# A state-space layer and a product-key expert layer on 8 cores: ScalarE's last-cycle order, weight loads in slices, new homes for a chunk and for residual tiles, one selection

## The chip, the cores and the metric

The kernel runs on the 8 cores of one Trainium2 chip, the same program on each, with no exchange between them. Every core computes 2048 of the 16384 tokens. The time is the device time of the slowest core, in microseconds. A core has TensorE (PE: matrix products; PEld is its weight load), VectorE (DVE), ScalarE (ACT), GpSimd (POOL) and SyncE (SP), each with its own in-order stream of instructions, and 16 DMA engines that all of them share. Engines wait for each other by semaphores.

## The reference, cut to what matters

```python
# layer 1, per sequence of 4096 tokens, 1024 features
a = -softplus(A_diag);  x_t = a * x_{t-1} + u_t @ Bmat.T;  y = x @ Cmat.T + u @ Dmat.T
act = gelu(y);  n = layernorm(act, eps) * gamma + beta     # clamped to +-1e6
x1 = layernorm(u + n)
# layer 2: dense and experts
q = x1 @ W_q.T;  sim = q . keys          # 2 x 4 heads x 64 keys
top 8 of the 8 x 8 sums of the two top-8 lists -> 8 of 64 x 64 = 4096 experts per head
w = silu((x1 . down_embed[e]) * softmax(scores));  experts = sum_e w * up_embed[e]
dense = silu(x1 @ W_up.T) @ W_down.T
out = layernorm(x1 + dense + experts)
```

## The kernel before

**First part, about 0 to 330 us.** A core has its own 2048 tokens as four chunks of 512 (`u_own`) and the 2048 before them (`u_pre`), of which it needs only the last state. TensorE multiplies each chunk by `bmt`, VectorE runs the recurrence over it (`dve_scan`), and for each of 16 token tiles of 128 (`NT`) TensorE makes y in two halves (`pe_y_half`), ScalarE the gelu (`act_gelu`), GpSimd the small statistics (`pool_first`, `pool_second`, one column each), VectorE the first norm with the residual (`dve_norm`: its last step adds `utk`, the tile of u loaded by SP), ScalarE the second norm in bf16 (`act_norm`), TensorE its transpose (`pe_tr`), ScalarE its copy (`act_trev`), TensorE the similarities (`pe_sims`), VectorE the top-8 and the differences (`dve_c1`), ScalarE the exponentials (`act_exp`), VectorE the scaling (`dve_c2`). SP stores the transposed tile (`store_x1t`) and the per-tile gate vectors (`store_xy`) to HBM. These steps of one tile are spread over up to five turns of the loop over tiles, the order being written out by hand for each engine. All 16 x1 tiles stay in SBUF as float32 (`acc`, 4 KB per partition each, 0 to 64 KB).

**Second part, 16 cycles of about 56 us.** `NR` = 4 ranges of 1024 experts (and of 1024 rows of W_up), times four chunks of 512 tokens: cycle n has range n // 4 and chunk n % 4. In a cycle TensorE does for four token tiles x1 @ down_embed (`pe_g`, into two banks), then the eight output halves of the cycle before (`pe_out`: dense and expert products), then eight blocks of W_up (`pe_up`, in three banks in turn, so block i waits for ScalarE's `act_h` of block i - 3). ScalarE copies the `pe_g` products (`act_gev`), makes the gates' silu over 4096 elements (`act_silu`) and the silu of the W_up blocks (`act_h`). VectorE makes the gate arguments of each token tile q: `dve_select` (is this key pair in the top 8), `dve_first`, `dve_second`, `dve_arg`, each over 4096 elements, then `dve_sum` behind the silu; and it adds the outputs to `acc` (`dve_acc`). SP transposes the summed gates by DMA (`transpose_gates`) for `pe_out` and loads the next gate vectors (`load_xy`). In the last range the finished tiles get their last norm: ScalarE's two sums (`act_stat2`), GpSimd's `pool_small2`, ScalarE's `act_fin`, and the stores.

The weights come from HBM as float32 and are cast to bf16 by GpSimd's DMA queue (`load_half`), in halves of 128 x 4096: `det` (down_embed), `wupt`, `wdnt`, `uem` (up_embed). Each semaphore is one per half and counts 16 per DMA. Their first loads are issued in `pool_all`: `det` at the start, `wupt` in turn 12 ahead of `pool_first(13)`, `wdnt` and `uem` after the last y.

All tiles are places in one arena, by hand: `at(kb, ...)`. The third own chunk (`uT[6]`) has `u_slot[2]` at 56 KB, where `wq` lies until it is folded into `wk` (`s_fold`), so it is issued in turn 2 on GpSimd. The single `utk` is at 176 KB, and SP loads it for tile i after `dve_norm(i - 1)` (`s_ln` counts 4 per tile).

Of the kernel before, what the change touches and what calls it, by code (L numbers as in the profile page):

```python
# [7 lines left out]
F32 = mybir.dt.float32  # L8
# [6 lines left out]
D = 1024  # L15
# [8 lines left out]
NCY = NR * NCH  # L24
EPS = 1e-5
# [7 lines left out]
def build_nc():  # L33
# [53 lines left out]
    u_slot = [at(136, KC * CH, BF16), at(144, KC * CH, BF16), at(56, KC * CH, BF16)]  # L87
# [3 lines left out]
    utk = at(176, D, F32)  # L91
# [48 lines left out]
    s_utk, s_softplus = sem("s_utk"), sem("s_softplus")  # L140
# [67 lines left out]
    def sync_all(sp):  # L208
# [7 lines left out]
        for i in range(NT):  # L216

            if i > 0:
                sp.wait_ge(s_ln, 4 * i)
            sp.dma_start(utk, u_tok[i * 128:(i + 1) * 128, :]).then_inc(s_utk, 16)  # L220
            if i >= 3:
                store_x1t(sp, i - 3)
            if i == 8:

                sp.wait_ge(s_x1st[0], 32)
                sp.wait_ge(s_x1st[1], 32)
                load_x1T(sp, 0)
            if i >= 5:
                store_xy(sp, i - 5)
            if i == 14:  # L230

                sp.wait_ge(s_y, 8)
                load_xy(sp, 0)
                load_xy(sp, 1)
                load_xy(sp, 2)
# [3 lines left out]
        sp.wait_ge(s_y, NT)  # L239
        load_x1T(sp, 1)  # L240
# [21 lines left out]
        sp.wait_ge(s_out_sp, 16 * 6)  # L262

# [40 lines left out]
    def load_half(g, dst, src, r, h, sems):  # L304
        g.dma_start(half(dst, h), src[2 * r + h]).then_inc(sems[h], 16)  # L305

    def pool_all(g):
# [15 lines left out]
        g.dma_start(id_b[:], identm).then_inc(s_id, 16)  # L323
        g.wait_ge(s_u0[0], 1)
# [5 lines left out]
        for i in range(NT):  # L330
            if i == 2:

                g.wait_ge(s_fold, KC)
                load_uT(g, NCH + 2)
# [200 lines left out]
    def pe_g(t, n, tt):  # L535
# [3 lines left out]
        for h in range(2):  # L539
# [4 lines left out]
            if tt == 0 and n % NCH == 0:  # L544
                t.wait_ge(s_wg[h], 16 * (n // NCH + 1))
# [5 lines left out]
    def pe_up(t, n, i):  # L551
        if n % NCH == 0 and i % 4 == 0:
            t.wait_ge(s_wu[i // 4], 16 * (n // NCH + 1))
# [13 lines left out]
    def pe_out(t, n, k):  # L567
# [5 lines left out]
        if n % NCH == 0:  # L573
            t.wait_ge(s_wd[h], 16 * (n // NCH + 1))
            t.wait_ge(s_we[h], 16 * (n // NCH + 1))
# [73 lines left out]
    def act_gelu(sc, i):  # L649
        for h in range(2):  # L650
            if h == 0:
                sc.wait_ge(s_y, i + 1)
            sc.activation(acc[i][:, h * 512:(h + 1) * 512], y_bank(i, h)[:], AF.Gelu,
                          accum_out=st[i % 2][:, h:h + 1]).then_inc(s_gelu, 1)
# [167 lines left out]
    def act_cycle(sc, n):  # L822
# [24 lines left out]
        if last:  # L847
            act_fin(sc, done)
            act_stat2(sc, n - 1, 3)
        for i in range(8):  # L850
            act_h(sc, n, i)
            if i % 2 == 1 and n == 3:
                act_x1(sc, 12 + i // 2)
            if i == 3 and n == 3:
                act_silu(sc, q + 2)
            if i == 5:
# [28 lines left out]
    def dve_norm(v, i):  # L885
# [12 lines left out]
        v.wait_ge(s_utk, 16 * (i + 1))  # L898
        v.scalar_tensor_tensor(z, z, 1.0, utk, ALU.mult, ALU.add, accum_out=s[:, 10:11]).then_inc(s_ln, 1)
# [3 lines left out]
    def dve_c1(v, i):  # L903
        b = 6 * i
        psim = sim_bank(i)
        sx = psim[:, 0:256].rearrange("p (h j) -> p h j", h=HEADS)
# [18 lines left out]
        if i > 0:  # L925
# [4 lines left out]
        v.tensor_tensor(ex[:, 0:256].rearrange("p (h j) -> p h j", h=HEADS), sx,  # L930
                        mxx[:, :, 0:1].to_broadcast([128, HEADS, 64]), ALU.subtract)
        v.tensor_tensor(ex[:, 256:512].rearrange("p (h j) -> p h j", h=HEADS), sy,
                        mxy[:, :, 0:1].to_broadcast([128, HEADS, 64]), ALU.subtract)
# [23 lines left out]
    def dve_select(v, n, tt):  # L957
# [6 lines left out]
        for h in range(HEADS):  # L964
            m = v.tensor_tensor(m5[:, :, h], x2[:, :, h][:, :, None, :].to_broadcast([128, 16, 32, 2]),  # L965
                                th[:, h][:, None].to_broadcast([128, 16, 32, 2]), ALU.is_ge)
        m.then_inc(s_mask, 1)
# [235 lines left out]
```

## Time and profile before

| | us |
|---|---|
| median of 3 runs | 1244.58 (1243.44 to 1248.68) |
| profiled execution, own time | 1244.8 |
| its slowest core (core 5), first to last instruction | 1243.2 |
| spans of the other cores | 1234.7 to 1242.7 |
| TensorE busy | 1168.6 |
| VectorE busy | 1013.0 |
| ScalarE busy | 591.0 |
| GpSimd busy | 173.2 |

Every view is of core 5. A row of the order of time has start, duration, engine, line, operation, output and input, how many instructions were merged, and in brackets how long the engine was idle before and what ended that.
### The profile page before, as it was taken

The numbers are of one execution on the slowest core, as the hardware profiler recorded it, in microseconds if no ns is written. First come the engines' busy times: TensorE is split into PE (matmuls) and PEld (weight loads), VectorE is DVE, ScalarE is ACT, GpSimd is POOL, SyncE is SP. The second block draws the span as 40 slices with busy tenths as digits, with TensorE's granted clock in tenths as the row PEclk, the third lists the DMA queues.
The fourth block names the chain that finished last, engine by engine and source line by source line (L and its number), as shares of the span: only waits on it lengthen the run. The fifth ranks groups of instructions, "written<-read, shape, count | busy, mean of one in ns | idle before, by whom it ended". The sixth has DMA issues, their size and how long they took to land.

```text
span 1243.2 us, 16380 instructions; the slowest of 8 cores (1234.7 to 1243.2 us)
## 1 busy us (share of the span) xinstructions
PE 1168.6 (94%) x5440; PEld 525.1 (42%) x5440; DVE 1013.0 (81%) x1241; ACT 591.0 (48%) x632; POOL 173.2 (14%) x252
## 2 busy tenths in 40 slices
PE   5999899997889999799999999999999999999986
PEld 2444344443333444244444444444444444443433
DVE  2865589979797999979779798979879797978753
ACT  0005377887745363634263434435353445656561
POOL 4003323354000000000000000000000001515240
PEclk9999999998999999899999999999999999999998
DMA  9996524275721226559221527913134783323131
GB/s 151 169 178 119 119 74 131 71 179 149 162 76 34 77 38 141 93 115 165 53 76 35 117 61 138 200 44 85 35 80 90 141 164 86 100 54 93 39 106 68
DMA packets 103906, 127.59 MB, mean 103 GB/s; under 512 B 71568, under 2 KB 71696, under 8 KB 98576
## 3 DMA queue, kind: packets, MB, share of 16 engines
q0 software_dynamic: 9648, 54.17, 23.9%
q1 hardware_dynamic: 94032, 71.86, 23.1%
q8 instruction: 45, 0.74, 0.3%
q10 hardware_dynamic: 144, 0.52, 0.2%
q14 instruction: 37, 0.30, 0.1%
HBM read 141.90 MB, written 16.78 MB: 128 GB/s over the span
## 4 chain that ended last, share of the span: by engine, by line
PE 74%; DVE 8%; issue 7%; ACT 6%; DMA 4%; POOL 1%; DVEq 0%; ACTq 0%; another core or an unknown queue 0%; SPq 0%; POOLq 0%
PE ps L547 15%; PE ps L563 15%; PE ps L586 13%; PE ps L582 13%; PE ps L461 6%; PE ps L483 3%; PE ps L490 3%; PE ps L429 2%; DVE arena L990 2%; ACT arena L716 2%; PE ps L531 2%; DVE arena L982 1%; DMA xy_h<-arena 1%; DVE arena L995 1%; ACT arena L720 1%
## 5 line engine op out<-in xcount | busy, mean ns | idle before, releaser
L716 ACT ACTIVATE arena<-arena 128x4096 bf16<-128x4096 bf16 x64 | 231.4, 3616 | 268.7 <-DVE arena L990 268.5
L586 PE MATMUL ps<-arena 128*128 128x512 bf16 x1024 | 244.4, 382 | 4.9 <-DMA arena<-arena 4.9
L563 PE MATMUL ps<-arena 128*128 128x512 bf16 x1024 | 229.8, 385 | 17.4 <-ACT arena L720 17.4
L582 PE MATMUL ps<-arena 128*128 128x512 bf16 x1024 | 242.9, 380 | 3.1 <-ACT arena L720 3.1
L547 PE MATMUL ps<-arena 128*128 128x512 bf16 x1024 | 232.0, 385 | 11.1 <-ACT arena L712 11.1
L1017 DVE TENSOR_TENSOR arena<-arena,ps 128x512 f32<-128x512 f32 x128 | 87.6, 684 | 93.0 <-PE ps L586 92.4
L563 PEld LDWEIGHTS ps<-arena 128*128 128x128 bf16 x1024 | 100.9, 99 | 143.2 <-issue 27.0
L547 PEld LDWEIGHTS ps<-arena 128*128 128x128 bf16 x1024 | 100.5, 99 | 140.0 <-issue 26.4
L965 DVE TENSOR_TENSOR arena<-arena 128x1024 bf16<-128x1024 uint16 x256 | 159.5, 686 | 0.0
L586 PEld LDWEIGHTS ps<-arena 128*128 128x128 bf16 x1024 | 100.7, 98 | 127.8 <-issue 8.6
L582 PEld LDWEIGHTS ps<-arena 128*128 128x128 bf16 x1024 | 100.4, 98 | 124.8 <-issue 4.7
L975 DVE TENSOR_TENSOR arena<-arena 128x4096 bf16<-128x4096 bf16 x64 | 146.5, 2289 | 4.2 <-DVE arena L965 0.5
L990 DVE TENSOR_TENSOR arena<-arena 128x4096 bf16<-128x4096 bf16 x64 | 146.5, 2289 | 3.2
L982 DVE TENSOR_TENSOR arena<-arena 128x4096 bf16<-128x4096 bf16 x64 | 146.2, 2285 | 0.0
L712 ACT ACTIVATE arena<-ps 128x512 bf16<-128x512 f32 x128 | 75.5, 597 | 106.7 <-PE ps L547 106.6
L720 ACT ACTIVATE arena<-ps 128x512 bf16<-128x512 f32 x128 | 72.4, 593 | 63.5 <-PE ps L563 63.3
L995 DVE TENSOR_TENSOR arena<-arena 128x2048 bf16<-128x2048 bf16 x64 | 78.1, 1220 | 26.3 <-ACT arena L716 26.3
L461 PE MATMUL ps<-arena 128*128 128x512 bf16 x384 | 87.5, 381 | 4.1 <-DMA arena<-u_own 4.1
L875 DVE TENSOR_TENSOR_SCAN arena<-a_fm,arena,ps 128x512 bf16<-128x512 f32 x48 | 61.1, 1278 | 36.9 <-PE ps L461 31.2
L305 POOL DMA_DIRECT2D arena<-det x8 | 4.3, 555 | 442.1 <-PE ps L547 442.1
L483 PE MATMUL ps<-arena 128*128 128x512 bf16 x256 | 61.7, 384 | 0.0
L490 PE MATMUL ps<-arena 128*128 128x512 bf16 x256 | 60.5, 379 | 0.0
(96 smaller groups left out, 837.6 us busy)
## 6 DMA issues: line engine op xcount, KB each, us to landing
arena<-x1t_h SPq DMA_DIRECT2D x16, 1024.0 KB, 6.9
arena<-xy_h SPq DMA_DIRECT2D x64, 256.0 KB, 2.8
arena<-det POOLq DMA_DIRECT2D x8, 1024.0 KB, 14.4
arena<-u_tok SPq DMA_DIRECT2D x16, 512.0 KB, 4.0
arena<-wupt POOLq DMA_DIRECT2D x8, 1024.0 KB, 14.6
arena<-wdnt POOLq DMA_DIRECT2D x8, 1024.0 KB, 11.5
arena<-uem POOLq DMA_DIRECT2D x8, 1024.0 KB, 17.1
out<-arena POOLq DMA_DIRECT2D x10, 512.0 KB, 3.0
```

The source lines that it names most:

```text
L461: m = t.matmul(bank[:], bmt_blk(kc, n), uT[g][:, kc * CH:(kc + 1) * CH], start=(kc == 0), stop=(kc == KC - 1))
L483: t.matmul(bank[:], uT[NCH + c][:, kc * CH + o: kc * CH + o + 128], dmt_s[:, kc * D + h * 512: kc * D + (h + 1) * 512], start=(kc == 0), s ...
L490: m = t.matmul(bank[:], xs[c % 2][:, n * CH + o: n * CH + o + 128], cmt_s[:, n * D + h * 512: n * D + (h + 1) * 512], start=False, stop=(n ...
L547: m = t.matmul(ps[h][:], x1T[n % 2][:, tt * D + kc * 128: tt * D + (kc + 1) * 128], half(wg, h)[:, kc * 512:(kc + 1) * 512], start=(kc == ...
L563: m = t.matmul(up_bank(idx)[:], half(wu, i // 4)[:, kc * 512 + (i % 4) * 128: kc * 512 + (i % 4 + 1) * 128], rhs[:, kc], start=(kc == 0), ...
L582: t.matmul(bank[:], hs[:, ic * CH + tt * 128: ic * CH + (tt + 1) * 128], half(wd, h)[:, ic * 512:(ic + 1) * 512], start=(ic == 0), stop=False)
L586: m = t.matmul(bank[:], sT[(4 * n + tt) % 6][:, ec * 128:(ec + 1) * 128], half(we, h)[:, ec * 512:(ec + 1) * 512], start=False, stop=(ec = ...
L716: sc.activation(mw[q % 2], mw[q % 2], AF.Silu, scale=1.0 / XS).then_inc(s_silu, 1)
L965: m = v.tensor_tensor(m5[:, :, h], x2[:, :, h][:, :, None, :].to_broadcast([128, 16, 32, 2]), th[:, h][:, None].to_broadcast([128, 16, 32, ...
L975: v.tensor_tensor(m4, m4, x2[:, :, None, :].to_broadcast([128, 64, 32, 2]), ALU.mult).then_inc(s_mask, 1)
L982: v.tensor_tensor(m3, m3, y[:, None, :].to_broadcast([128, 16, 256]), ALU.mult).then_inc(s_mask, 1)
L990: v.tensor_tensor(m4, m4, g3[:, :, None, :].to_broadcast([128, 16, HEADS, 64]), ALU.mult).then_inc(s_arg, 1)
```

## The change

1. **ScalarE's order in the last range** (`act_cycle`, n = 13 to 15): `act_fin(done)` and the last `act_stat2` move from ahead of the eight `act_h` to behind the second and the fourth. In cycle 15 alone, the second `act_fin` and the last silu move from behind the sixth `act_h` to behind the eighth.
2. **Weight loads in slices**: `load_half` issues four DMAs of 128 x 1024 in place of one of 128 x 4096. The waits on the four kinds of weights count `16 * PARTS`.
3. **The third own chunk's home**: 128 KB, the later place of the first `x1T`, instead of 56 KB. It is issued with the other first loads, ahead of `det`, and no longer in turn 2. The load of the first `x1T` moves on SP from turn 8 to turn 12.
4. **Residual tiles a turn ahead**: `utk[i]` is `acc[i + 2]`, the place of the x1 tile two turns later (the last two lie at 176 and 156 KB), so SP loads tile i + 1 where it loaded tile i. `act_gelu(i)` waits for `dve_norm(i - 2)`. SP's load of the second `x1T`, whose place now has the last residual tile, waits for `dve_norm(15)`.
5. **One selection**: `dve_select` is one instruction over all four heads, and `dve_c1` subtracts both maxima in one.

```diff
-    u_slot = [at(136, KC * CH, BF16), at(144, KC * CH, BF16), at(56, KC * CH, BF16)]
+    u_slot = [at(136, KC * CH, BF16), at(144, KC * CH, BF16), at(128, KC * CH, BF16)]
-    utk = at(176, D, F32)
+    utk = [acc[i + 2] for i in range(NT - 2)] + [at(176, D, F32), at(156, D, F32)]
...
         for i in range(NT):
-            if i > 0:
+            if i == 0:
+                load_utk(sp, 0)
+            else:
                 sp.wait_ge(s_ln, 4 * i)
-            sp.dma_start(utk, u_tok[i * 128:(i + 1) * 128, :]).then_inc(s_utk, 16)
+            if i + 1 < NT:
+                if i + 1 == NT - 1:
+                    sp.wait_ge(s_y, 12)
+                load_utk(sp, i + 1)
             if i >= 3:
                 store_x1t(sp, i - 3)
-            if i == 8:
+            if i == 12:
+                sp.wait_ge(s_y, 12)
                 sp.wait_ge(s_x1st[0], 32)
                 sp.wait_ge(s_x1st[1], 32)
                 load_x1T(sp, 0)
...
         sp.wait_ge(s_y, NT)
+        sp.wait_ge(s_ln, 4 * NT)
         load_x1T(sp, 1)
...
+    def load_utk(sp, i):
+        sp.dma_start(utk[i], u_tok[i * 128:(i + 1) * 128, :]).then_inc(s_utk[i % 2], 16)
...
     def load_half(g, dst, src, r, h, sems):
-        g.dma_start(half(dst, h), src[2 * r + h]).then_inc(sems[h], 16)
+        w = KC * 512 // PARTS
+        for k in range(PARTS):
+            g.dma_start(half(dst, h)[:, k * w:(k + 1) * w], src[2 * r + h][:, k * w:(k + 1) * w]).then_inc(sems[h], 16)
...
         g.dma_start(id_b[:], identm).then_inc(s_id, 16)
+        load_uT(g, NCH + 2)
...
-            if i == 2:
-                g.wait_ge(s_fold, KC)
-                load_uT(g, NCH + 2)
...
                 sc.wait_ge(s_y, i + 1)
+                if i >= 2:
+                    sc.wait_ge(s_ln, 4 * (i - 1))
...
-        if last:
-            act_fin(sc, done)
-            act_stat2(sc, n - 1, 3)
         for i in range(8):
             act_h(sc, n, i)
+            if last and i == 1:
+                act_fin(sc, done)
+            if last and i == 3:
+                act_stat2(sc, n - 1, 3)
...
-            if i == 5:
+            if i == (7 if n == NCY - 1 else 5):
                 if last:
                     act_fin(sc, done + 1)
                 if n > 3:
                     act_silu(sc, q + 3)
...
-        v.tensor_tensor(ex[:, 0:256].rearrange("p (h j) -> p h j", h=HEADS), sx,
-                        mxx[:, :, 0:1].to_broadcast([128, HEADS, 64]), ALU.subtract)
-        v.tensor_tensor(ex[:, 256:512].rearrange("p (h j) -> p h j", h=HEADS), sy,
-                        mxy[:, :, 0:1].to_broadcast([128, HEADS, 64]), ALU.subtract)
+        v.tensor_tensor(ex[:, 0:512].rearrange("p (g j) -> p g j", g=8), psim[:].rearrange("p (g j) -> p g j", g=8),
+                        mx8.rearrange("p (g a) -> p g a", g=8)[:, :, 0:1].to_broadcast([128, 8, 64]), ALU.subtract)
...
-        for h in range(HEADS):
-            m = v.tensor_tensor(m5[:, :, h], x2[:, :, h][:, :, None, :].to_broadcast([128, 16, 32, 2]),
-                                th[:, h][:, None].to_broadcast([128, 16, 32, 2]), ALU.is_ge)
-        m.then_inc(s_mask, 1)
+        v.tensor_tensor(m5, x2[:, :, :, None, :].to_broadcast([128, 16, HEADS, 32, 2]),
+                        th[:, None].to_broadcast([128, 16, HEADS, 32, 2]), ALU.is_ge).then_inc(s_mask, 1)
```

How the instructions then stand: ScalarE in cycle 15, before, from the silu of gate tile 62 on (L716 is `act_silu`, L738 `act_fin`, L728 and L730 `act_stat2`, L720 `act_h`):

```order
L716 ACTIVATE arena<-arena 128x4096
L738 ACTIVATE arena<-arena,st 128x1024
L728 ACTIVATE arena,st<-arena 128x1024
L730 ACTIVATE arena,st<-arena 128x1024
L720 ACTIVATE arena<-ps 128x512 x6
L738 ACTIVATE arena<-arena,st 128x1024
L716 ACTIVATE arena<-arena 128x4096
L720 ACTIVATE arena<-ps 128x512 x2
L738 ACTIVATE arena<-arena,st 128x1024 x6
```

The same place after the change (L729 is `act_silu`, L751 `act_fin`, L741 and L743 `act_stat2`, L733 `act_h`):

```order
L729 ACTIVATE arena<-arena 128x4096
L733 ACTIVATE arena<-ps 128x512 x2
L751 ACTIVATE arena<-arena,st 128x1024
L733 ACTIVATE arena<-ps 128x512 x2
L741 ACTIVATE arena,st<-arena 128x1024
L743 ACTIVATE arena,st<-arena 128x1024
L733 ACTIVATE arena<-ps 128x512 x4
L751 ACTIVATE arena<-arena,st 128x1024
L729 ACTIVATE arena<-arena 128x4096
L751 ACTIVATE arena<-arena,st 128x1024 x6
```

The first two `act_h` have moved ahead of the last norm's steps, and all eight ahead of the last silu.

GpSimd in turn 12, before: the end of `pool_second(11)`, the W_up loads, `pool_first(13)`:

```order
L404 TENSOR_TENSOR arena<-st,mhalf 128x1
L406 TENSOR_SCALAR arena<-st,arena 128x1
L305 DMA arena<-wupt 128x4096 x2
L385 TENSOR_SCALAR st<-st 128x1
L387 TENSOR_SCALAR st<-st 128x1
L389 TENSOR_SCALAR st<-st 128x1
L391 TENSOR_TENSOR st<-st,mhalf 128x1
```

and after:

```order
L415 TENSOR_TENSOR arena<-st,mhalf 128x1
L417 TENSOR_SCALAR arena<-st,arena 128x1
L319 DMA arena<-wupt 128x1024 x8
L396 TENSOR_SCALAR st<-st 128x1
L398 TENSOR_SCALAR st<-st 128x1
L400 TENSOR_SCALAR st<-st 128x1
L402 TENSOR_TENSOR st<-st,mhalf 128x1
```

Eight issues stand where two stood, ahead of the statistics that `dve_norm(13)` waits for.

## Rows read from the trace of the kernel before

**Rows 1.** Page, busy time of each engine, share of the span, instructions:

```profile
PE 1168.6 (94%) x5440; PEld 525.1 (42%) x5440; DVE 1013.0 (81%) x1241; ACT 591.0 (48%) x632; POOL 173.2 (14%) x252
```

**Rows 2.** Who waited for whom, TensorE: us in total, times, longest:

```profile
PE ps L563 <- ACT arena L720: 17.4, 6, 4.5
...
PE ps L586 <- DMA arena<-arena: 4.9, 1, 4.9
```

**Rows 3.** Order of time, TensorE, cycles 13 to 15:

```profile
1073.98 8.79 PE L563 MATMUL ps<-arena 128*128 128x512 bf16 x40 [2.82 <-ACT arena L720]
...
1132.40 10.48 PE L563 MATMUL ps<-arena 128*128 128x512 bf16 x40 [2.82 <-ACT arena L720]
...
1192.50 8.79 PE L563 MATMUL ps<-arena 128*128 128x512 bf16 x40 [2.82 <-ACT arena L720]
1204.40 2.80 PE L582 MATMUL ps<-arena 128*128 128x512 bf16 x8 [3.10 <-ACT arena L720]
1206.99 2.70 PE L586 MATMUL ps<-arena 128*128 128x512 bf16 x8
1209.54 1.89 PE L582 MATMUL ps<-arena 128*128 128x512 bf16 x8
```

**Rows 4.** Order of time, TensorE, at the third own chunk:

```profile
139.06 2.44 PE L461 MATMUL ps<-arena 128*128 128x512 bf16 x8 [3.59 <-DMA arena<-u_own]
141.29 3.07 PE L483 MATMUL ps<-arena 128*128 128x512 bf16 x8
```

**Rows 5.** Busy time of PE, PEld, DVE, ACT, POOL; PEclk, DMA share, GB/s:

```profile
466.00:530.00 64.00, 55.19 (x236) 23.82 (x234) 61.20 (x54) 29.39 (x22) 2.13 (x4) 0.92 0.58 119
581.00:637.00 56.00, 55.75 (x260) 25.10 (x258) 49.08 (x45) 23.70 (x22) 0.00 (x0) 1.00 0.39 87
```

**Rows 6.** Order of time, ScalarE, cycle 15:

```profile
1184.84 3.62 ACT L716 ACTIVATE arena<-arena 128x4096 bf16<-128x4096 bf16 x1 [2.55 <-DVE arena L990]
...
1191.78 1.55 ACT L720 ACTIVATE arena<-ps 128x512 bf16<-128x512 f32 x3
...
1198.43 1.23 ACT L738 ACTIVATE arena<-arena,st 128x1024 f32<-128x1024 f32 x1
1199.57 3.61 ACT L716 ACTIVATE arena<-arena 128x4096 bf16<-128x4096 bf16 x1
```

**Rows 7.** Order of time, all engines, from turn 12 on:

```profile
257.22 1.15 POOL L305 DMA_DIRECT2D arena<-wupt  x2
...
259.76 0.25 POOL L385 TENSOR_SCALAR st<-st 128x1 f32<-128x1 f32 x1 [1.39 <-ACT arena L658]
...
261.06 0.57 POOL L391 TENSOR_TENSOR st<-st,mhalf 128x1 f32<-128x1 f32 x1
...
262.12 1.28 DVE L892 SCALAR_TENSOR_TENSOR arena<-arena,st 128x1024 f32<-128x1024 f32 x1
...
277.76 0.64 ACT L702 ACTIVATE arena<-arena 128x512 uint16<-128x512 f32 x1 [2.95 <-DMA xy_h<-arena]
...
279.05 1.22 DVE L899 SCALAR_TENSOR_TENSOR arena<-arena 128x1024 f32<-128x1024 f32 x1 [3.58 <-DMA arena<-u_tok]
...
284.57 1.01 PE L517 MATMUL ps<-id_b,arena 128*128 128x128 bf16 x8 [6.91 <-ACT arena L671]
```

**Rows 8.** Issue to landing of the 16 gates stores (L282), whole run:

```profile
DMA to landing us min/median/max: 2.0/2.5/16.6
```

**Rows 9.** Issue to landing of the four W_down and uem loads at 301 us:

```profile
DMA to landing us min/median/max: 12.2/21.4/29.0
```

**Rows 10.** Groups by line, VectorE: busy us, mean ns, idle before:

```profile
L965 DVE TENSOR_TENSOR arena<-arena 128x1024 bf16<-128x1024 uint16 x256 | 159.5, 686 | 0.0
L975 DVE TENSOR_TENSOR arena<-arena 128x4096 bf16<-128x4096 bf16 x64 | 146.5, 2289 | 4.2 <-DVE arena L965 0.5
```

**Rows 11.** Order of time, TensorE, second `pe_g` tile of cycle 5:

```profile
637.82 7.50 PE L547 MATMUL ps<-arena 128*128 128x512 bf16 x34 [0.25 <-ACT arena L712]
```

**Rows 12.** Page, DMA issues: times issued, KB each, median us to landing:

```profile
arena<-u_pre POOLq DMA_DIRECT2D x7, 256.0 KB, 17.0
```

More of the change, by code:

```diff
@@ L24 @@
 NCY = NR * NCH
+PARTS = 4
 EPS = 1e-5
@@ L139, in build_nc @@
     s_uT = [sem("s_uT%d" % g) for g in range(2 * NCH)]
-    s_utk, s_softplus = sem("s_utk"), sem("s_softplus")
+    s_utk, s_softplus = [sem("s_utk0"), sem("s_utk1")], sem("s_softplus")
     s_bu, s_scan, s_init2 = sem("s_bu"), sem("s_scan"), sem("s_init2")
@@ L544, in pe_g @@
             if tt == 0 and n % NCH == 0:
-                t.wait_ge(s_wg[h], 16 * (n // NCH + 1))
+                t.wait_ge(s_wg[h], 16 * PARTS * (n // NCH + 1))
             for kc in range(KC):
@@ L552, in pe_up @@
         if n % NCH == 0 and i % 4 == 0:
-            t.wait_ge(s_wu[i // 4], 16 * (n // NCH + 1))
+            t.wait_ge(s_wu[i // 4], 16 * PARTS * (n // NCH + 1))
         idx = n * 8 + i
@@ L573, in pe_out @@
         if n % NCH == 0:
-            t.wait_ge(s_wd[h], 16 * (n // NCH + 1))
-            t.wait_ge(s_we[h], 16 * (n // NCH + 1))
+            t.wait_ge(s_wd[h], 16 * PARTS * (n // NCH + 1))
+            t.wait_ge(s_we[h], 16 * PARTS * (n // NCH + 1))
         if idx == 0:
@@ L897, in dve_norm @@
         v.wait_ge(s_ln, b + 3)
-        v.wait_ge(s_utk, 16 * (i + 1))
-        v.scalar_tensor_tensor(z, z, 1.0, utk, ALU.mult, ALU.add, accum_out=s[:, 10:11]).then_inc(s_ln, 1)
+        v.wait_ge(s_utk[i % 2], 16 * (i // 2 + 1))
+        v.scalar_tensor_tensor(z, z, 1.0, utk[i], ALU.mult, ALU.add, accum_out=s[:, 10:11]).then_inc(s_ln, 1)
     def dve_c1(v, i):
@@ L905, in dve_c1 @@
         psim = sim_bank(i)
-        sx = psim[:, 0:256].rearrange("p (h j) -> p h j", h=HEADS)
         sy = psim[:, 256:512].rearrange("p (h j) -> p h j", h=HEADS)
```

## The prediction

> **What bounds the kernel now.** I read the page's busy shares first, then TensorE's waits, its order of time, and at each wait the order of time of the engine waited for. TensorE is busy for 94% of 1243.2 us [rows 1]. So only its idle time, and the time in which its clock has fallen, can be won. The waits [rows 2] are led by ScalarE's, 17.4 us at the W_up blocks of `pe_up`. The order of time says where: three waits of 2.82 us, one in each of the last three cycles, and one of 3.10 us before the last outputs [rows 3]. Elsewhere stand a wait for the third own chunk [rows 4], and a stretch from 274 to 530 us where VectorE's chain is often the later one: near its end VectorE is busy 61.20 of 64 us while TensorE has 55.19 [rows 5]. The nine cycles after it are dense: TensorE 55.75 of 56 us [rows 5].
>
> **ScalarE's order in the last cycles.** In cycle 15, `act_silu` of tile 62 starts at 1184.84, lasts 3.62, then come one `act_fin` and the two sums of `act_stat2`, and the first `act_h` only at 1191.78 [rows 6]. TensorE has three banks for W_up, so its fourth block waits for that first `act_h`. After the change the first two `act_h` follow the silu directly, at 1188.4; the first ends at 1189.0, before TensorE ends its third block (it waits 2.82 us up to 1192.50, so that was at 1189.7). The wait goes, three times: 3 x 2.82 = 8.5. In one cycle the 40 matmuls after it took 10.48 where 8.79 is usual [rows 3]: the clock had fallen, 1.7 back. The moved `act_fin` (1.1 us) and `act_stat2` (2.3) now stand between blocks that come every 1.73 us with three banks of slack; I follow them to the last block and find it no later than silu 63, which waits for VectorE anyway. In cycle 15 alone `act_fin` and silu 63 (1198.43 and 1199.57 to 1203.1) go behind the eighth `act_h`. TensorE then waits for the last `act_h` alone: 0.60 and some 0.35 of hand-over, about 0.95 in place of 3.10: 2.15. The first two groups of outputs took 2.80 and 2.70 where 1.89 is usual [rows 3], 1.7 more if a wait of 0.95 leaves the clock up. Sum 8.5 + 1.7 + 2.15 + 1.7 = 14.0; without any clock time 10.6. What is queued behind: silu 63 ends 19.3 us after the cycle's W_up began, its gates are needed at about 37, and the bank of output 0 at 25. That is cover enough.
>
> **The third own chunk.** TensorE waits 3.59 us for it and then runs slow, 2.44 and 3.07 instead of 1.89 twice [rows 4]. In its new place it needs no `wq` to be done with, and is issued before the first `det` loads, at the program's start. The wait goes: 3.59 + 0.55 + 1.18 = 5.3. Bounds: 3.6, if the slow columns stay slow for another reason, and 5.3. What it passes: the two `det` loads land some 12 us later, needed 140 us later. The place at 128 is that of the first x1T, whose load on SP moves from turn 8 to turn 12. That is some 24 us before its use, but a 1 MB load now stands ahead of a gates store that ScalarE needs about 14 us later. I price that at nothing; at the worst it is the 3 us of the wait named next.
>
> **Residual tiles a turn ahead, weight loads in four.** At 277.76 ScalarE had waited 2.95 us for a gates store, and at 279.05 VectorE 3.58 us for its residual tile [rows 7]. Both are behind the W_up load issued at 257.22; a gates store took up to 16.6 us to land where 2.5 is the median [rows 8]. A turn ahead, the tile has 10 us more. The two waits that this adds cost nothing: `act_gelu(i)` waits for a count for which `act_stat(i - 2)`, ahead of it on ScalarE, waits already; and SP's load of the second x1T waits for `dve_norm(15)`, some 3 us before SP comes to it, with the last stores behind it, of which none is asked for within 10 us. The gates store gets no earlier issue, and now has that tile in front of it; it must gain by the slices. As big rows are cut to a quarter, I expect the small transfers to come through between them. Gain on VectorE's chain 3.6.
>
> Against it stands GpSimd: two issues took 1.15 us [rows 7], so eight take 4.6, 3.4 more. Behind them `pool_first(13)` had waited 1.39, so it is 2.0 late, and VectorE took its result 0.5 after it was there (262.12 against 261.63): 1.5 lost on the very chain. Net 2.1. Elsewhere GpSimd has nothing behind its issues. The loads of W_down and `uem` are the ones with little room: the slowest landed 29.0 us after issue [rows 9], near 332, needed at 345. With 12 more issues, 6.4 us, and needed earlier by what else is won, there remain some 6 us.
>
> The rule of the Trainium skill that speaks against slices is in DMA: Bandwidth & Descriptors, section Bandwidth: transfers of 1 MiB and more reach 75% of peak, and smaller ones pay a fixed part each. An estimate by that page's fit (2 us and the bytes by 436 GB/s) makes four slices 6 us dearer than one half if nothing overlaps. By that the four halves at 301 land about when they are needed, and the sum stays; the trace's loads of slice size say less than that (next).
>
> **Selection and subtraction.** Four comparisons of 1024 elements take 686 ns each, and the same kind of pattern over 4096 elements 2289 [rows 10]. With starts 0.60 apart and 0.2 of hand-over, four cost 2.59 before the next step, one 2.39: 0.2 saved, 64 times, 13 us of VectorE, most of it in idle time. On the path: two selections before 336, two before the transpose that TensorE awaits for 4.9 us at 372 [rows 2], three before 461, two before 523: 9 x 0.2 = 1.8. In cycles 4 to 12 a wait of 0.25 stands after silu [rows 11], which starts when VectorE is done: 9 x 0.2 = 1.8. The joined subtraction saves one start, 0.06 us, six times on the path: 0.3. Sum 3.9, from 0 (a slower pattern) to 4.5.
>
> **Sum.** 14.0 + 5.3 + 2.1 + 3.9 = 25.3. The profiled run took 1244.8, of which 1243.2 is the slowest core's span, and the median is 1244.58: it is a typical run. 1244.8 - 25.3 = **1219.5 us**. Lowest: nothing lost on GpSimd and the clock better kept through 284 to 330, 7 more: 1212. Highest of this case: no clock time in the end (3.4), the chunk worth 3.6 (1.7), nothing of the tile (2.1): 1227.
>
> **Rivals.**
>
> *Given back in the middle.* In turns 12 to 15 TensorE has no chunk products between the tiles any more, and VectorE's chain is already the later one; if the 5.3 us of the chunk are absorbed there, and the tile's gain with them, the sum is 17.9: 1227. Worse if the gates store lands later than before, behind one more tile: 3 more, 1230. For it: the 16.6 us. Against: in the turns before, VectorE still waits for TensorE at its scans, so it can start those turns earlier too.
>
> *Slower by a selection that falls out of the fast rate.* VectorE's cost per selection would double to some 4.6 us. It has 49.08 of 56 us in a cycle [rows 5]; four times 2.2 more makes 57.9 and with the gaps 58.5, so VectorE becomes the bound and twelve cycles grow by 2.8: +34, 1253. It decides from about 4 us a selection. Against: the other three products of that size have these very patterns and run at 2289 ns.
>
> *Slices land one after another.* By the nearest row, seven slices of this size at the start of the program landed after 17.0 us [rows 12], among two dozen loads in the queue, so they overlap. If each took 4 us by itself, the 16 at 551 us would need 64 where TensorE leaves 45: +19 in three cycles and +20 in the first, about 1297. It decides from 2.8 us a slice.
>
> The slices could also do nothing for the small transfers: then 277.76 stays and the sum is that of the first rival.
>
> **How the numbers follow.** Forecast case, 1212 to 1227: 0.73. Given back in the middle, 1223 to 1233: 0.15. Below 1212: 0.04. Slower selection: 0.03. Slices in turn: 0.02 slower, 0.03 in part, near no change. The range 1211 to 1231 leaves out less than 2 in 10. A measurement can tell about 0.5%, that is 6 us. Faster 0.92, same 0.04, slower 0.04.
>
> **What would show it.** The three waits of 2.82 gone and the last under 1 us; no wait for u_own at 135; the wait before the transposes of tile 13 (6.91 at 284.57) down by about 2, with none of VectorE for u_tok; selections at 2.29 us each; eight issues in 4.6 us at 257, with VectorE waiting for GpSimd behind them; no wait of TensorE for a weight. I would be wrong if the clock, once TensorE idles less, gives back much more than 3.4 us, or if ScalarE's moved sums delay a later block.

## The result, and the profile after

The changed kernel took 1237.82 us in the median of five executions, of which the three undisturbed ones took 1235.4 to 1237.8, beside 1244.69 for the kernel before: ratio 0.9925, 95% interval 0.9898 to 0.9953, so 9.3 us faster where 25.3 were forecast. Executions in which a whole die was disturbed, with mean clocks below 0.96 and down to 0.81, are left out of the counts and comparisons of this text, while the expectations count them in.

The profiled execution took 1236.17 us. The view of all cores (span, mean granted clock) says at once what is odd:

```profile
core 0: 1214.3 us, clock 0.987
...
core 3: 1215.0 us, clock 0.988
core 4: 1233.7 us, clock 0.965
core 5: 1234.3 us, clock 0.965
core 6: 1214.1 us, clock 0.987
```

Six of eight cores ended at 1214.1 to 1218.4 us; cores 4 and 5, neighbours, took some 18 us more. In the other two executions it was cores 2 and 3, and cores 0 and 1. The time is that of the slowest core. Windows of core 5 (busy time of PE, PEld, DVE, ACT, POOL; PEclk, DMA share, GB/s) place it:

```profile
302.00:304.00 2.00, 1.87 (x9) 0.71 (x8) 1.76 (x11) 1.37 (x2) 0.00 (x0) 1.00 1.00 124
306.00:308.00 2.00, 2.00 (x9) 0.85 (x8) 2.00 (x2) 1.97 (x3) 0.00 (x0) 0.81 1.01 174
...
340.00:460.00 120.00, 118.05 (x445) 48.41 (x444) 97.15 (x66) 52.96 (x42) 0.00 (x0) 0.80 0.23 54
466.00:480.00 14.00, 12.62 (x59) 5.61 (x58) 9.17 (x6) 8.97 (x8) 2.46 (x5) 1.00 0.25 50
581.00:637.00 56.00, 55.96 (x260) 25.27 (x259) 48.47 (x33) 23.38 (x20) 0.00 (x0) 1.00 0.50 96
```

and the same windows of core 0:

```profile
306.00:308.00 2.00, 1.93 (x9) 0.69 (x7) 1.90 (x2) 1.82 (x4) 0.00 (x0) 1.00 1.07 252
...
340.00:460.00 120.00, 111.15 (x490) 49.25 (x496) 107.10 (x69) 62.78 (x54) 1.40 (x3) 0.96 0.24 60
```

From about 304 us the granted clock of core 5 is 0.81, neither of the two levels that the kernel before shows. It stays there to about 463 us; around 398 us it is lower still for some microseconds (0.63 in 396 to 402 us), as core 0's is a little before (0.72 in 390 to 396). TensorE is busier than on core 0 (118.05 of 120 us for 111.15) and gets less done (445 products for 490). In the order of time of core 5, the same 24 products that take 5.34 us on core 7 take 6.47:

```profile
303.62 2.01 PE L542 MATMUL ps<-arena 128*128 128x512 bf16 x8
305.46 6.47 PE L574 MATMUL ps<-arena 128*128 128x512 bf16 x24
...
444.19 16.98 PE L574 MATMUL ps<-arena 128*128 128x512 bf16 x64
```

64 products take 16.98 us, where the full clock gives 13.98 (next fence). None of this is a wait, and the waits that the sum named went. TensorE in cycles 13 and 15, to compare with [rows 3]:

```profile
1072.47 13.98 PE L574 MATMUL ps<-arena 128*128 128x512 bf16 x64
...
1183.38 13.98 PE L574 MATMUL ps<-arena 128*128 128x512 bf16 x64
1198.31 1.89 PE L593 MATMUL ps<-arena 128*128 128x512 bf16 x8 [0.94 <-ACT arena L733]
1200.03 1.89 PE L597 MATMUL ps<-arena 128*128 128x512 bf16 x8
```

All eight W_up blocks run without a gap; the last wait is 0.94 for 3.10 (forecast 0.95), and the outputs behind it take 1.89. Turn 12 of core 5, all engines, and TensorE's next transposes, to compare with [rows 7]:

```profile
251.12 4.32 POOL L319 DMA_DIRECT2D arena<-wupt  x8
...
257.49 1.29 DVE L906 SCALAR_TENSOR_TENSOR arena<-arena,st 128x1024 f32<-128x1024 f32 x1 [1.44 <-POOL st L402]
...
276.60 1.01 PE L528 MATMUL ps<-id_b,arena 128*128 128x128 bf16 x8 [5.08 <-ACT arena L684]
```

Eight issues take 4.32 us, VectorE waits 1.44 for GpSimd behind them, and TensorE's wait is 5.08 for 6.91 (on the eight cores 5.1 each, for 4.4 to 8.6 before). The waits for `u_tok` and the gates store are gone; the 16 gates stores (first line) answer to [rows 8], the sixteen slices issued from 292.7 on (second) to [rows 9], and the selection to [rows 10]:

```profile
DMA to landing us min/median/max: 2.0/3.5/12.6
...
DMA to landing us min/median/max: 7.0/17.8/27.8
...
L975 DVE TENSOR_TENSOR arena<-arena 128x4096 bf16<-128x4096 uint16 x64 | 146.2, 2285 | 0.0
```

No wait for `u_own` is left among TensorE's waits:

```profile
PE ps L528 <- ACT arena L684: 9.0, 2, 5.1
PE ps L440 <- DVE arena L1051: 8.9, 1, 8.9
PE ps L558 <- ACT arena L725: 7.0, 4, 3.4
PE ps L574 <- ACT arena L733: 6.8, 3, 4.2
```

### The profile page after: what moved, and what is told of

Same layout as the page of the kernel before. It is cut to its first block, busy times and chain, and to the rows that moved or that the text cites. A ratio compares the mean times of both kernels' runs of the same rounds, so it can differ in the third digit from the quotient of the medians.

```text
span 1234.3 us, 16284 instructions; the slowest of 8 cores (1214.1 to 1234.3 us)
## 1 busy us (share of the span) xinstructions
PE 1187.5 (96%) x5440; PEld 530.2 (43%) x5440; DVE 999.7 (81%) x1033; ACT 591.1 (48%) x632; POOL 239.6 (19%) x348
## 4 chain that ended last, share of the span: by engine, by line
PE 88%; issue 3%; ACT 3%; DMA 2%; DVE 2%; POOL 1%; DVEq 0%; ACTq 0%; POOLq 0%; SPq 0%
PE ps L558 18%; PE ps L597 17%; PE ps L574 17%; PE ps L593 17%; PE ps L472 7%; PE ps L501 3%; PE ps L494 3%; PE ps L440 2%; PE ps L542 2%; DMA arena<-arena 1%; DMA arena<-bmt 1%; PE ps L528 0%; DVE arena L975 0%; POOL arena L319 0%; ACT L709 0%
## 5 line engine op out<-in xcount | busy, mean ns | idle before, releaser
L729 ACT ACTIVATE arena<-arena 128x4096 bf16<-128x4096 bf16 x64 | 231.4, 3616 | 271.8 <-DVE arena L999 271.8
L597 PE MATMUL ps<-arena 128*128 128x512 bf16 x1024 | 248.0, 386 | 1.3 <-DMA arena<-arena 1.3
L593 PE MATMUL ps<-arena 128*128 128x512 bf16 x1024 | 248.0, 386 | 0.9 <-ACT arena L733 0.9
L558 PE MATMUL ps<-arena 128*128 128x512 bf16 x1024 | 237.1, 391 | 7.4 <-ACT arena L725 7.0
L574 PE MATMUL ps<-arena 128*128 128x512 bf16 x1024 | 234.6, 391 | 6.8 <-ACT arena L733 6.8
L558 PEld LDWEIGHTS ps<-arena 128*128 128x128 bf16 x1024 | 101.9, 100 | 140.5 <-issue 41.4
L574 PEld LDWEIGHTS ps<-arena 128*128 128x128 bf16 x1024 | 102.3, 100 | 135.8 <-issue 37.7
L597 PEld LDWEIGHTS ps<-arena 128*128 128x128 bf16 x1024 | 101.4, 99 | 127.2 <-issue 21.7
L593 PEld LDWEIGHTS ps<-arena 128*128 128x128 bf16 x1024 | 101.5, 99 | 126.6 <-issue 21.1
L984 DVE TENSOR_TENSOR arena<-arena 128x4096 bf16<-128x4096 bf16 x64 | 146.5, 2289 | 4.6 <-DVE arena L975 0.9
L975 DVE TENSOR_TENSOR arena<-arena 128x4096 bf16<-128x4096 uint16 x64 | 146.2, 2285 | 0.0
L991 DVE TENSOR_TENSOR arena<-arena 128x4096 bf16<-128x4096 bf16 x64 | 146.2, 2285 | 0.0
L1004 DVE TENSOR_TENSOR arena<-arena 128x2048 bf16<-128x2048 bf16 x64 | 78.0, 1220 | 32.5 <-ACT arena L729 32.5
L733 ACT ACTIVATE arena<-ps 128x512 bf16<-128x512 f32 x128 | 72.9, 592 | 64.2 <-PE ps L574 63.8
L319 POOL DMA_DIRECT2D arena<-det x32 | 17.1, 569 | 445.6 <-PE ps L558 445.6
L472 PE MATMUL ps<-arena 128*128 128x512 bf16 x384 | 87.0, 379 | 0.0
L494 PE MATMUL ps<-arena 128*128 128x512 bf16 x256 | 60.5, 379 | 0.0
L501 PE MATMUL ps<-arena 128*128 128x512 bf16 x256 | 60.5, 379 | 0.0
```

The costliest lines, as they stand in the source:

```text
L472: m = t.matmul(bank[:], bmt_blk(kc, n), uT[g][:, kc * CH:(kc + 1) * CH], start=(kc == 0), stop=(kc == KC - 1))
L494: t.matmul(bank[:], uT[NCH + c][:, kc * CH + o: kc * CH + o + 128], dmt_s[:, kc * D + h * 512: kc * D + (h + 1) * 512], start=(kc == 0), s ...
L501: m = t.matmul(bank[:], xs[c % 2][:, n * CH + o: n * CH + o + 128], cmt_s[:, n * D + h * 512: n * D + (h + 1) * 512], start=False, stop=(n ...
L558: m = t.matmul(ps[h][:], x1T[n % 2][:, tt * D + kc * 128: tt * D + (kc + 1) * 128], half(wg, h)[:, kc * 512:(kc + 1) * 512], start=(kc == ...
L574: m = t.matmul(up_bank(idx)[:], half(wu, i // 4)[:, kc * 512 + (i % 4) * 128: kc * 512 + (i % 4 + 1) * 128], rhs[:, kc], start=(kc == 0), ...
L593: t.matmul(bank[:], hs[:, ic * CH + tt * 128: ic * CH + (tt + 1) * 128], half(wd, h)[:, ic * 512:(ic + 1) * 512], start=(ic == 0), stop=False)
```

## Experiments

Two questions: are the terms of the sum right, and what puts a pair of cores at 0.81? "A low pair" is an execution in which two neighbours have a mean clock of 0.957 to 0.967, where the others have 0.975 and more, and end some 12 to 30 us after them.

### The parts alone, on the kernel before

**`act_only`**: ScalarE's order alone.

```diff
-        if last:
-            act_fin(sc, done)
-            act_stat2(sc, n - 1, 3)
         for i in range(8):
             act_h(sc, n, i)
+            if last and i == 1:
+                act_fin(sc, done)
+            if last and i == 3:
+                act_stat2(sc, n - 1, 3)
...
-            if i == 5:
+            if i == (7 if n == NCY - 1 else 5):
```

> The kernel before with ScalarE's order of the last cycles alone. By the sum it is worth 14.0 us: 1230.6, with the three waits of 2.82 us gone and the last one near 0.95, and every core's clock near 0.98. Theory 1 (the low clock of 0.81 on one pair of cores at 300 to 460 us comes with the first part's changes: the third chunk's home or the residual tiles): no pair shows it here, as nothing before 1063 us is changed. Theory 2 (a pair of cores falls to it by chance in any kernel of this kind): a pair shows it here in most runs, and the time is near 1247. Theory 3 (the moved order itself brings it): it shows in the last three cycles only, not at 300 us.

Ratio 0.9877 (0.9857 to 0.9897): 15.3 us, for 14.0 in the sum. The interval is 12.8 to 17.8 us. No low pair in four executions.

**`home_utk`**: the chunk's new place and the residual tiles; **`home_only`**: the chunk alone.

```diff
-    u_slot = [..., at(56, KC * CH, BF16)]
+    u_slot = [..., at(128, KC * CH, BF16)]
-    utk = at(176, D, F32)
+    utk = [acc[i + 2] for i in range(NT - 2)] + [...]   # home_utk alone
```

> The kernel before with the third own chunk's home and the residual tiles a turn ahead, in one piece each. By the sum: 5.3 and 3.6 us less (nothing lost on GpSimd, two issues as before), so 1236. ScalarE's wait for a gates store at the end of turn 15 stays or grows, as the weights come in big rows: then 1238. Theory 1: one pair of cores falls to the clock of 0.81 for some 160 us from 300 us on and is 17 us longer than the others, about 1250 to 1253, slower than before. Theory 2: the same as often as in the kernel before.

> The kernel before with the third own chunk in its new place alone; the residual tiles stay single. My sum: -5.3 us, 3.6 at the least: 1240.2 to 1241.9. Chunk and residual tiles together gave 4.6. Rival A, the chunk is worth its 5.3 and the residual tiles nothing or a loss while loads are whole: 1240. Rival B, the chunk's gain is absorbed where VectorE's chain is the later one (turns 12 to 15), and the tiles gave the rest: 1243 or more.

0.9963 (0.995 to 0.9977), 4.6 us; and 0.9969 (0.9957 to 0.9981), 3.9 us. The chunk is worth 3.9, between the bounds of 3.6 and 5.3, and its interval (2.4 to 5.4 us) takes in both; the 0.7 that the tiles add while loads are whole can't be told from nothing. So most of it is the chunk, as rival A had it; whether the chunk is worth the whole 5.3 isn't told. In `home_utk` VectorE's wait for `u_tok` is gone on every core, but ScalarE waits for a gates store on seven of eight, for 1.4 to 4.9 us (0.4 to 4.6 before).

**`slices_only`** and **`sel_only`**: the four slices, and the selection with the joined subtraction.

```diff
+PARTS = 4            # slices_only
...
-        for h in range(HEADS):
-            m = v.tensor_tensor(m5[:, :, h], ...)
+        v.tensor_tensor(m5, ...)     # sel_only
```

> The kernel before with the four slices per weight load and nothing else. My sum had no gain of its own for the slices, a loss of 1.5 us by GpSimd's six further issues in turn 12, and the help for the gates store inside the 3.6 of the residual tile: 1245 to 1248. Theory 1 with the slices alone: a pair of cores low in some runs, near 1262. Theory 2, that the pair's clock needs all cores in step through turns 12 to 15, which waits keep apart in the kernel before: no pair low.

> The kernel before with the one selection and the joined subtraction and nothing else. My sum: -3.9 us (0.2 at nine selections on the chain, 0.2 in nine cycles, 0.3 by the subtraction), so 1241.6 beside a kernel before at 1245.5. What the runs so far leave for it, the changed kernel's 25.2 less 15.3 for ScalarE's order, 4.6 for chunk and residual tiles and 2.4 for the slices, is 2.9. Rival: the saving is hidden in VectorE's idle time, within 1 us of before.

0.9981 (0.997 to 0.9992), 2.4 us faster where I had a loss of up to 1.5. ScalarE's wait for the gates store is gone on all eight cores, and VectorE's for `u_tok` is at most 1.9 us, for up to 5.1 before: the slices help the small transfers more than their issues cost. 0.9977 (0.9963 to 0.9991), 2.9 us (1.1 to 4.6) for 3.9. The five sum to 15.3 + 3.9 + 0.7 + 2.4 + 2.9 = 25.2.

### What goes with the low pair

**`late_chunk`**: the changed kernel with the third chunk issued in turn 2 again. **`no_slices`**: with whole loads.

```diff
-        load_uT(g, NCH + 2)      # late_chunk: back to turn 2, behind s_fold
...
-PARTS = 4
+PARTS = 1                    # no_slices, no_slices_2
```

> The changed kernel with the third own chunk issued in turn 2 again (its new home stays), so that TensorE pauses at 135 us as before. Theory 1 in its first form (the missing pause at 135 us is what brings the low clock on): no pair of cores at 0.81, all cores near 1214 + 5 = 1219 to 1222, and the time too, faster than the changed kernel's 1237. In its second form (something between 250 and 300 us brings it on, the tiles or the slices): the pair is there still, 1240.

> The changed kernel with one DMA for each half of the weights (PARTS = 1). If the slices bring the low clock on a pair of cores (more small descriptors, denser transfers at 300 us), it is gone and the time is near 1218 to 1222. If not, the pair is there and the time is 1236 to 1242. Apart from the clock: GpSimd's eight issues in turn 12 become two, 1.5 us back on VectorE's chain, but ScalarE's wait for the gates store comes back (2 to 5 us), so undisturbed cores at 1216 to 1221 against 1214 to 1218.

Four of `late_chunk`'s five executions took 1224.6 to 1226.1, one 1242.3 with a low pair, so the chunk isn't it. `no_slices` took 1220.3 to 1223.2 in five (ratio 0.9802, 0.9785 to 0.982) with none: some 15 us under the changed kernel's first result.

**`after_again`**: the changed kernel, unchanged, in the next session; **`only_301`**, **`but_301`**: slices for the four first W_down and up_embed halves alone, and for all but these.

```diff
+        parts = PARTS if r == 0 and (sems is s_wd or sems is s_we) else 1   # only_301
+        parts = 1 if r == 0 and (sems is s_wd or sems is s_we) else PARTS   # but_301
```

> The changed kernel once more, word for word, to see how often a pair of cores stays at a granted clock of 0.97 for the whole span (0.81 between about 304 and 462 us). It did in 3 of 3 undisturbed runs, 1235.4 to 1237.8. Theory 1, the slices bring it on: again in most runs, median near 1237. Theory 2, it is a matter of the chip or of chance and could meet each of these kernels: seldom, as in one of five runs with the third chunk late and none of five without slices, and then the median is 1217 to 1220, three below the kernel without slices at 1221.8, by what its quickest six cores showed (1214 to 1218).

> The changed kernel with slices only for the four first loads of W_down and up_embed, which GpSimd issues at about 300 us, just ahead of the place where the pair's clock fell; every other half is one DMA again. Theory 1 in its narrow form, the sixteen slices at 300 us bring the clock down: as often as in the changed kernel, near 1237 then. If other slices do it, or none: no pair low, and 1219 to 1223. Either way GpSimd's four extra issues at 257 us per kind are gone, which I price at 1.5 us of gain against the changed kernel.

> The complement: every half in four slices but the four first halves of W_down and up_embed. Theory 1 in its narrow form: no pair low, 1218 to 1222. If it is the slices of turn 12 or all together: pair low as often as in the changed kernel. Theory 2: no difference from the changed kernel in this call.

The changed kernel took 1220.68 here, ratio 0.9798 (0.978 to 0.9816), with no low pair in four; `only_301` 1222.8 and `but_301` 1218.4 to 1221.9, none either (0.9815, 0.9798 to 0.9831; 0.9793, 0.9774 to 0.9811). Theory 1 in its narrow form had no support, and it looked like chance. So the changed kernel was timed again, beside versions of it.

**`after_third`**, **`after_fourth`**: once more, in two sessions. **`no_slices_2`** beside the latter.

> The changed kernel once more, word for word. A pair of cores at a clock of 0.97 for the span came in 3 of 3 undisturbed runs of the first session and in none of 4 of the second (median 1220.68); among other kernels with slices in single runs (late_chunk, slices_only, but_301), and in none of those with whole loads. If it is an event that comes and goes by itself: mostly 1219 to 1223 here, with at most one or two runs at 1235 to 1238. If it is in the kernel: in half of the runs or more.

> The changed kernel, word for word, beside its version without slices in one call. Theory: a pair low in one to three of some five runs (1235 to 1240), the rest at 1219 to 1223. Rival, the event belongs to single chips: all or none of the runs of this call, in the version without slices too.

> The changed kernel with whole weight loads (PARTS = 1) once more. So far the changed kernel itself had a pair of cores at a clock of 0.96 to 0.97 in 7 of 15 executions, other kernels with slices in 3 of 28, kernels with whole loads in none of some 90, among them 6 of this one. Theory, the slices go with it: none here again, every run of an undisturbed chip at 1220 to 1224. Rival, it comes with TensorE's denser work through turns 12 to 15, whatever the loads: one to three of six here too.

0.9824 (0.978 to 0.9868) with a low pair in two of five, and 0.9874 (0.981 to 0.9939) with one in four of six, each time another pair of the four; beside that `no_slices_2` had none in four, 1222.2 to 1224.3.

**`parts2`**: two slices per half. **`only_257`**: slices for the first W_up halves, in turn 12, alone. **`wup_later`**, **`wup_later_2`**: all slices, but those eight issues stand behind the statistics of tile 14.

```diff
-            if i == 12:                    # wup_later
-                g.wait_ge(s_bu, blk(7, KC - 1))
-                for h in range(2):
-                    load_half(g, wu, wupt, 0, h, s_wu)
             if i + 1 < NT:
                 pool_first(g, i + 1)
             pool_second(g, i)
+            if i == 13:
+                ...
```

> The changed kernel with two slices per half in place of four. Time with no pair low: 1.3 us by the ScalarE-to-GpSimd wait of turn 12 is half gone (four issues for eight), and the small transfers get through half as well: between 1220.7 (four slices) and 1221.8 (whole). Theory, that the slices go with the low pair: seldom here, no more than in the others; rival: as in the version without slices.

> The changed kernel with slices for the first W_up halves in turn 12 alone. These are the loads that the gates store and the residual tile of tile 13 meet, and behind whose issue VectorE waits 1.44 us for GpSimd. With slices only at 300 us the kernel took 1222.8, with all 1220.7, with all but those at 300 us 1221.0. So if the gain of 2 us of the slices lies in turn 12: 1220.7 to 1221. If it lies in the later ranges: 1222.8. Pair low: seldom or never.

> The changed kernel with the eight first W_up issues moved on GpSimd from ahead of the statistics of tile 13 to behind those of tile 14, where GpSimd is idle for 4.4 us. VectorE waits 1.44 us for GpSimd at the old place. Theory, that wait costs its length on the chain: 1.5 us faster than the changed kernel in the same call, so about 1219. Rival: issued 18 us later, the slices land near 296 to 300, W_up is needed at 302, and they collide with the gates stores at 277: no gain or 1 to 4 us slower.

> The changed kernel with the first W_up issues behind the statistics of tile 14, once more: the same slices in number and size, but neither the eight issues ahead of tile 13's statistics nor these slices' transfers in turn 12. Kernels with the slices in turn 12 had a pair of cores low in 10 of 21 (the changed kernel), 3 of 6 (slices in turn 12 alone), 1 of 5 and 1 of 7 executions; this one in none of 4. Theory, it is what turn 12 looks like with the slices: none here again, 1219 to 1221 in the undisturbed runs, the best version. Rival, any slices will do: one to three of some six.

`only_257` had a low pair in three of five; `parts2` in none of five (1220.0 to 1223.4); `wup_later` in none of eight, 1220.17 and 1219.98, ratio 0.9798 both times (0.9782 to 0.9814, 0.9785 to 0.9811). So it goes with what stands in turn 12. That is either the slices' transfers or GpSimd's eight issues.

**`whole6`**: whole loads everywhere, and six small stores issued on GpSimd ahead of the first W_up loads, eight issues in all.

```diff
+                for k in range(6):
+                    g.dma_start(dum[k], id_b[:, 0:128]).then_inc(s_dum, 16)
                 for h in range(2):
                     load_half(g, wu, wupt, 0, h, s_wu)
```

> Whole loads everywhere, but six small stores (32 KB each, to a scratch tensor that nobody reads) issued on GpSimd ahead of the first W_up loads in turn 12. So GpSimd has eight issues there as in the changed kernel, and VectorE waits for it as there, while the W_up halves arrive whole. It tells GpSimd's part from the transfers'. Cost of the eight issues: 1.5 us on the chain, so 1224 beside 1222.3 for whole loads without them, if the wait of VectorE counts. Pair low: if GpSimd's delay (tile 13's transposes 10.9 us behind tile 12's on every core) is what goes with it, in a third to a half of the runs; if the slices' even transfers are, none.

A low pair in four of six (1238.7 to 1243.1), twice with a second pair, once of the same die, so that cores 4 to 7 all had 0.965 or 0.966; the two others took 1222.2 and 1222.7. No weight is sliced here. Turn 12 of `whole6`, core 5:

```profile
253.15 3.29 POOL L355 DMA_DIRECT2D dum_h<-id_b  x6
256.43 1.10 POOL L321 DMA_DIRECT2D arena<-wupt  x2
...
259.57 1.29 DVE L910 SCALAR_TENSOR_TENSOR arena<-arena,st 128x1024 f32<-128x1024 f32 x1 [1.49 <-POOL st L406]
```

It is the changed kernel's turn 12 (4.39 us of issues, VectorE 1.49 late), and so is what follows from it on TensorE. One thing more is the same: no core of `whole6` waits for the gates store, where every core of `no_slices` does (0.7 to 5.3 us). Its W_up loads are whole, but issued 3.3 us later, so slices are not the only thing that takes this wait away. All cores of `whole6` have the transposes of tile 13 10.9 us behind those of tile 12, as all cores of the changed kernel. In `wup_later_2`, core 4:

```profile
272.23 4.32 POOL L319 DMA_DIRECT2D arena<-wupt  x8
...
277.02 0.61 PE L528 MATMUL ps<-id_b,arena 128*128 128x128 bf16 x8 [3.97 <-ACT arena L684]
...
278.60 1.29 DVE L906 SCALAR_TENSOR_TENSOR arena<-arena,st 128x1024 f32<-128x1024 f32 x1 [1.45 <-POOL st L402]
```

the distance is 9.8 on every core, and VectorE's wait for GpSimd is still there, one tile later. With whole loads alone the cores differ, from 9.8 to 14.9 us. Core 4 of `no_slices`, one of the late ones:

```profile
252.46 1.15 POOL L319 DMA_DIRECT2D arena<-wupt  x2
...
279.75 1.01 PE L528 MATMUL ps<-id_b,arena 128*128 128x128 bf16 x8 [6.88 <-ACT arena L684]
```

| changed kernel and its versions | GpSimd's issues ahead of tile 13's statistics | executions | with a low pair | the others, us |
|---|---|---|---|---|
| changed kernel, four sessions | 8 | 18 | 9 | 1219.2 to 1222.6 |
| `only_257` | 8 | 5 | 3 | 1221.5, 1222.0 |
| `but_301` | 8 | 4 | 0 | 1218.4 to 1221.9 |
| `late_chunk` | 8 | 5 | 1 | 1224.6 to 1226.1 |
| `whole6` | 8 | 6 | 4 | 1222.2, 1222.7 |
| `parts2` | 4 | 5 | 0 | 1220.0 to 1223.4 |
| `no_slices`, `no_slices_2` | 2 | 9 | 0 | 1220.3 to 1224.3 |
| `only_301` | 2 | 5 | 0 | 1222.6 to 1223.4 |
| `wup_later`, `wup_later_2` | 0 | 8 | 0 | 1219.3 to 1224.0 |

Eight issues there: 17 of 38. Fewer: none of 27. Side by side in one session the two kinds had it in 7 of 11 and none of 9, in 4 of 6 and none of 4, in 2 of 5 and none of 4, in 1 of 5 and none of 5, and once in none of 8 and none of 5. Two executions outside the table bear on it: with cores 0 to 3 of `but_301` at 0.815 to 0.823, its cores 4 and 5 were at 0.966, as in a low pair, so its 0 of 4 doesn't show that it is free of them; and one of `parts2` had cores 4 and 5 at 0.951 and 6 and 7 at 0.970, which may be one or not. The kernel before had one in 67, and the parts alone one in 37, in `slices_only`, which has the eight issues too (one in its 11). So the eight issues are neither enough nor needed for it: it comes without them, but seldom, and is frequent only with them in the changed kernel's turn 12.

## Why the prediction was wrong, point by point

**The number.** 1219.5 was forecast with 1211 to 1231, and 1237.8 was measured. The changed kernel's nine executions without a low pair have a median of 1220.7, and in the session where it had none its gain is 25.2, for a sum of 25.3. So most waits were read rightly, and the time of the slowest core was still missed by 18 us. That the sum fits to 0.1 is luck: by the runs of the parts I had ScalarE's order 1.3 too low, the chunk 1.4 too high, tiles and slices 1.0 too low and the selection 1.0 too high, and each run is known only to some 1.4 to 2.5 us.

**The step that failed** is the one on GpSimd: "so eight take 4.6, 3.4 more ... 1.5 lost on the very chain. Net 2.1." Its mechanism stood (4.32 us, VectorE 1.44 late); that this wait is all that the issues cost did not. The 1.5 is there in its own stretch: from the transposes of tile 12 to those of tile 15 every core of the changed kernel takes 28.5 to 28.7 us, and every core of `parts2`, with four issues, 27.0 to 27.1. `wup_later` takes 28.5 too, as its delay has only moved to tile 14. Whether it reaches the end isn't shown: `parts2` is no faster (median 1222.2 for 1220.7), and `whole6` without a low pair (1222.2 and 1222.7, for 1222.6 with whole loads and no stores) also lacks the gates-store wait, which may hide it. But with the eight issues, in half of the changed kernel's executions, a pair of cores goes to 0.81 of the clock, for 159 us in the trace, and the kernel takes some 16 us more (medians 1236.2 and 1220.7). I looked for no cost of the issues but the wait.

**The clock.** I had it only as something to win, 3.4 us, and named "gives back much more" as the danger; it was taken on other ground. No rival had it either: all kept the clock at the two levels of the kernel before, in whose 67 executions a low pair came once.

**ScalarE's order**: right, 15.3 for 14.0, which lies in the interval. The waits went, and no moved sum delayed a block.

**The third chunk**: 3.9 alone, 5.3 forecast; in the changed kernel, by `late_chunk`, 1225.4 (median of its four) less 1220.7, 4.7, over several sessions. In its own place core 5 got back what was forecast, wait and clock time: with 5.4 us less from the last products before the chunk to the next transposes (6.90 for 12.34), the two groups of [rows 4] stand in the trace after as

```profile
134.77 1.89 PE L472 MATMUL ps<-arena 128*128 128x512 bf16 x8
136.50 1.89 PE L494 MATMUL ps<-arena 128*128 128x512 bf16 x8
```

But core 5 had one of the longest waits for it: the eight cores before waited 1.6 to 3.8 us. The sum took the price of one core for that of the kernel; whether this or a later loss makes 3.9 of 5.3, or only the noise, stays open.

**Residual tiles and slices**: net 2.1 forecast. Alone they gave 0.7 and 2.4; the slices are worth 1.9 in the changed kernel (its nine at 1220.7, against 1222.6 for nine with whole loads). The total is near the forecast, but its split was off: most of it is the slices'. The Trainium skill's page DMA: Bandwidth & Descriptors, section Anatomy of one DMA — SWDGE (gpsimd) path, has a fixed part for each transfer, by which I had estimated four slices as 6 us dearer. Here the sixteen slices landed after 17.8 us in the median and 27.8 at the most, the four halves before after 21.4 and 29.0 [rows 9]: many are in flight at once, and that extra doesn't show.

**Selection**: 2285 ns each as forecast (2289), 2.9 us in all for 3.9, which lies in its interval. The doubling of the selection's cost and slices landing one after another (1253, 1297) did not come.

**Given back in the middle** did not come as forecast either: TensorE's wait at tile 13 fell by 1.8 us on core 5. On the three cores where it had been 4.4 to 4.8 us it grew to 5.1; on the other five it fell.

**What stays open.** The eight issues in that place go with the low pair, with the slices and without; how they lead to it isn't shown. In the changed kernel and its versions with eight issues nearly every core has the same distances between its transposes, 10.9, 8.0 and 9.7 us (10.1 to 14.4 for the first of them before the change), so neighbours may meet the restart of dense work at 300 us together. But `wup_later` too is even (9.8, 9.0, 9.7) and `but_301` has 10.9 with no low pair in four. Starting times of the cores against each other are not in these views, and no run set them apart, so that stays a guess. One session of four had none at all in four executions of the changed kernel; whether the chip plays a part isn't settled.

## What to carry to other kernels

When the time is that of the slowest of several cores, read the span and granted clock of all of them first, and run a changed kernel in more than one session: here the same kernel measured 0.9925 and 0.9798. Treat a block of DMA issues on GpSimd as an instruction with a length, and put it behind the statistics that the vector chain awaits: `wup_later` keeps every gain of the change (1220, 2.0% below the kernel before), without the low pair in eight executions. Slice loads for the small transfers that must pass them, not for bandwidth, and no finer than needed: two slices (1220.0 to 1223.4, median 1222.2) were within 1.5 us of four, with four issues ahead of the statistics. Price a wait on all cores, not on the one that the page shows.

## What the runs showed of the hardware

TensorE's granted clock has a third level here, 0.81. On two neighbouring cores it came some 4 us after a return to the full clock (0.71 in 296 to 300 us, 1.00 in 300 to 304, 0.81 from 306 on) and stayed for 159 us, while the six other cores, with the same work, were granted 1.00 in 304 to 308 us. Before it, both cores of the pair had waited for ScalarE at tile 15 (3.8 to 3.9 us) and run at the lower level; the six others had too. It ended at 463 us in the middle of products, with no wait of TensorE at that point, and did not come back in the dense cycles after it (1.00 in 581 to 637 and in all of 640 to 1180 us). The Trainium skill, TensorE: Matmul & The Clock Gate, Part 1 (Seeing it yourself), has a peak-current limit that takes a whole die to 13/16 of the clock once three of its cores run dense matmuls. The level agrees, 0.81; the extent doesn't, as here two cores of four had it, and all eight ran dense cycles at 1.00.
